# A decoder layer with routed experts: the expert stage joined to the block of the shared part

### What does this kernel compute?

```python
def _L0_ffn_ref(hidden_states, wg, shared_w1, shared_w2, expert_w1, expert_w2):
    TOPK = 8
    NUM_EXPERTS = 64
    FFN = 768
    CAPACITY = 160
    ...
    x = hidden_states.reshape(T, H)
    shared_out = _swiglu(x, shared_w1, shared_w2)
    logits = x.astype(jnp.float32) @ wg.T
    gates = jax.nn.softmax(logits, axis=-1)
    w_topk, idx_topk = jax.lax.top_k(gates, TOPK)
    ...
    buf = jnp.zeros((NUM_EXPERTS, CAPACITY, H), x.dtype).at[se, rank].set(x[st], mode='drop')
    h = jnp.einsum('ech,efh->ecf', buf, expert_w1)
    x1, x2 = jnp.split(h, 2, axis=-1)
    out = jnp.einsum('ecf,ehf->ech', x1 * jax.nn.silu(x2), expert_w2)
    ...
    combined = jnp.zeros((T, H), x.dtype).at[st].add(y)
    return (shared_out + combined).reshape(B, S, H)
```

### Which lines change?

The second block is gone: its programs for the five engines now follow the shared part's in the same block, without the meeting of the engines. SyncE issues the second expert's weight load once the shared weights have been split, and loads the first two experts' token numbers when all scatters have landed. Their gathers no longer wait for the shared part's output to be stored, only for its fourth chunk. The ring of four gathered row buffers now lies in `X`, the buffer that held the layer's input. The late scatters of GpSimd, which ran in a loop and first copied the wanted places and tokens to small buffers, are written out for all 16 sequences and read the tables where they lie.

```diff
+        ffn.close()
+        ffn = ExitStack()
+        RING = 4
+        xg = [X[0:HC, 2 * ROW * i:2 * ROW * (i + 1)].rearrange("p (c r) -> p c r", c=2) for i in range(RING)]
...
         with nc.Block() as block:
             @block.sync
...
                 store(1, 1)
+                eng.wait_ge(w_split, W_SPLITS)
+                eng.dma_start(ew_sb[1][:], ew[1]).then_inc(loaded_ew[1], 16)
...
                 store(NCH - 2, 0)
+                for par in range(2):
+                    eng.wait_ge(scattered[par], 8 * B * TOPK)
+                    eng.wait_ge(late[par], 8 * B * TOPK)
+                load_idx(0, 0)
+                load_idx(1, 1)
                 store(NCH - 1, 1)
-                for par in range(2):
-                    eng.wait_ge(y_st[par], 8 * NCH)
+                experts(eng, body)
...
             @block.tensor
...
                 output(NCH - 1, 1)
...
+                    if n == 0:
+                        eng.wait_ge(y_made, 2 * NCH)
...
+                eng.wait_ge(y_made, 2 * (NCH - 1))
+                turn(0, 0)
+                eng.wait_ge(gated, FT * NCH)
+                experts(eng, body)
+                turn_back(E - 1, 1)
...
             @block.gpsimd
...
-                def body(b, par):
-
-                    reach(eng, late[par], (b - par) * 8 * TOPK)
-                    alone(eng)
-                    pl.tensor_copy(late_now[par][:], slot_idx[:, bass.ds(b * T * TOPK + TOPK, TOPK)]).then_inc(taken, 1)
-                    pl.tensor_copy(late_row[par][:], tokens[:, bass.ds(b * T + 1, 1)]).then_inc(taken, 1)
-                    eng.wait_ge(taken, 2 * b + 2)
-                    alone(eng)
-                    for j in range(TOPK):
-                        scatter(late_now[par][:, j:j + 1], late_row[par][:], late[par])
-
...
-                body(0, 0)
-                body(1, 1)
-                with eng.Fori(1, B // 2) as i:
-                    body(2 * i, 0)
-                    body(2 * i + 1, 1)
+                for b in range(B):
+                    reach(eng, late[b % 2], b // 2 * 16 * TOPK)
+                    for j in range(TOPK):
+                        c = b * T * TOPK + TOPK + j
+                        scatter(slot_idx[:, c:c + 1], tokens[:, b * T + 1:b * T + 2], late[b % 2])
                 for par in range(2):
                     eng.wait_ge(scattered[par], 8 * B * TOPK)
                     eng.wait_ge(late[par], 8 * B * TOPK)
...
-        with nc.Block() as block:
...
+                for par in range(2):
+                    eng.wait_ge(rows_st[par], 8 * B)
+                eng.wait_ge(init_st, 48)
+                eng.wait_ge(y_made, 2 * 3)
                 fetch(0, 0)
                 fetch(1, 1)
+                for par in range(2):
+                    eng.wait_ge(y_st[par], 8 * NCH)
                 experts(eng, body)
```

More of the change, by code:

```diff
@@ L370, in decoder_layer @@
         tail.close()
+        idx = [sb(f"idx{i}", [HC, 2], I32) for i in range(4)]
         ew_sb = [sb("ew0", [P, EW]), arena[:, 0:EW]]
@@ L404, in tile_of @@
             return w[:].rearrange("p k (half f) -> p (k half) f", half=2)[:, :, j * P:(j + 1) * P]
-        late_now = [fsb(f"late_now{i}", [P, TOPK], U32) for i in range(2)]
-        late_row = [fsb(f"late_row{i}", [P, 1], I32) for i in range(2)]
-        taken = sem("taken")
         late = [sem(f"late{i}") for i in range(2)]
@@ L427, in chunks, with experts, uses @@
             body(NCH - 1, 1, True)
+        ffn.close()
+        ffn = ExitStack()
+        RING = 4
+        xg = [X[0:HC, 2 * ROW * i:2 * ROW * (i + 1)].rearrange("p (c r) -> p c r", c=2) for i in range(RING)]
+        xgT = [fsb(f"xgT{i}", [P, K2, CAP]) for i in range(2)]
+        sge = [fsb(f"sge{i}", [P, FT // 2 * CAP]) for i in range(2)]
+        gTe = [fsb(f"gTe{i}", [P, FT * CAP]) for i in range(2)]
+        oTe = [fsb(f"oTe{i}", [P, K2 * CAP]) for i in range(2)]
+        yse = [fsb(f"yse{i}", [HC, 2, C]) for i in range(2)]
+        in_idx = [sem(f"in_idx{i}") for i in range(RING)]
+        fetched = [sem(f"fetched{i}") for i in range(RING)]
+        added = [sem(f"added{i}") for i in range(2)]
+        e_turned, e_copied, e_hid, e_acted, e_gated, e_out, e_summed, e_back, e_scaled = (sem(n) for n in (
+            "e_turned", "e_copied", "e_hid", "e_acted", "e_gated", "e_out", "e_summed", "e_back", "e_scaled"))
+        HALF = FT // 2 * CAP
+        def experts(eng, body):
+            for e in range(RING):
+                body(e, e, e)
+            with eng.Fori(1, E // RING - 1) as i:
+                for k in range(RING):
+                    body(RING * i + k, k, RING + k)
+            for e in range(E - RING, E):
+                body(e, e % RING, e)
+        def uses(e, k):
+            return (e - k) * (16 // RING) + 16
         with nc.Block() as block:
@@ L555, in _, with load_idx, body @@
                     store(2 * i - 1, 1)
-                store(NCH - 2, 0)
+                names = slot_tok.rearrange("(e p c) o -> e p (c o)", c=2, p=HC)
+                def load_idx(e, k):
+                    reach(eng, added[k % 2], (e - k % 2) * 16 - 16 * RING + 32)
+                    eng.dma_start(idx[k][:], names[bass.ds(e, 1), :, :].rearrange("o p c -> p (o c)"))\
+                        .then_inc(in_idx[k], 16)
+                def body(e, k, n):
+                    if n >= 2:
+                        reach(eng, e_out, e - 1)
+                        eng.dma_start(ew_sb[k % 2][:], ew[bass.ds(e, 1), :, :].rearrange("o p n -> p (o n)"))\
+                            .then_inc(loaded_ew[k % 2], 16)
+                    if n < E - 2:
+                        load_idx(e + 2, (k + 2) % RING)
+                store(NCH - 2, 0)
+                for par in range(2):
[3 more added lines that the diff above has]
+                load_idx(1, 1)
                 store(NCH - 1, 1)
-                for par in range(2):
-                    eng.wait_ge(y_st[par], 8 * NCH)
+                experts(eng, body)
             @block.tensor
@@ L799, in _, with turn @@
                 output(NCH - 1, 1)
+                TB = bank[4]
+                def turn(e, k4):
+                    eng.wait_ge(fetched[k4], 2 * uses(e, k4))
+                    reach(eng, e_copied, e)
+                    for k in range(K2):
+                        for c in range(2):
+                            ins = pe.transpose(TB[:, k * CAP + c * HC:k * CAP + (c + 1) * HC],
+                                               xg[k4][:, c, k * P:(k + 1) * P], ident[0:HC, 0:HC])
+                    ins.then_inc(e_turned, 1)
@@ new lines, in turn_back, with body @@
+                def turn_back(e, par):
+                    eng.wait_ge(e_summed, e + 1)
+                    reach(eng, e_scaled, e)
+                    for c in range(2):
+                        for k in range(K2):
+                            ins = pe.transpose(bank[7][0:HC, c * C + k * P:c * C + (k + 1) * P],
+                                               oTe[par][:, k * CAP + c * HC:k * CAP + (c + 1) * HC], ident[:])
+                    ins.then_inc(e_back, 1)
+                def body(e, k4, n):
+                    par = k4 % 2
+                    wa, wb = expert_weights(par)
+                    eng.wait_ge(loaded_ew[par], (e - par) * 8 + 16)
+                    eng.wait_ge(e_copied, e + 1)
+                    for half in range(2):
+                        reach(eng, e_gated, 2 * e + half - 1)
+                        for side in range(2):
+                            for j in range(FT // 2):
+                                f = side * FF + (half * (FT // 2) + j) * P
+                                for k in range(K2):
+                                    ins = pe.matmul(bank[2 * half + side][:, j * CAP:(j + 1) * CAP],
+                                                    wa[:, k, f:f + P], xgT[par][:, k, :],
+                                                    start=(k == 0), stop=(k == K2 - 1))
+                        ins.then_inc(e_hid, 1)
+                        if half == 0 and n >= 1:
+                            turn_back(e - 1, 1 - par)
+                    if n < E - 1:
+                        turn(e + 1, (k4 + 1) % RING)
+                    if n == 0:
+                        eng.wait_ge(y_made, 2 * NCH)
+                    reach(eng, e_summed, e)
+                    for half in range(2):
+                        eng.wait_ge(e_gated, 2 * e + half + 1)
+                        for c in range(K2):
+                            for j in range(half * (FT // 2), (half + 1) * (FT // 2)):
+                                ins = pe.matmul(bank[5 + c][:, 0:CAP], wb[:, j, c * P:(c + 1) * P],
+                                                gTe[par][:, j * CAP:(j + 1) * CAP],
+                                                start=(j == 0), stop=(j == FT - 1))
+                    ins.then_inc(e_out, 1)
@@ L933, in _, with copy, copy_sums, body @@
                 chunks(eng, body)
+                def copy(e, par):
```

(90 more changed lines are left out.)

### What does the profiler show before the change?

The page is one execution under the profiler, slowest core; times in us unless marked ns, Lnnn a source line. Parts: engine busy times, 40 slices in busy tenths (PEclk is TensorE's granted clock), DMA queues, the critical chain, the costliest instruction groups (busy, mean ns, idle before and its releaser), DMA issues. The chain is left out here.

```text
span 1660.3 us, 33557 instructions
## 1 busy us (share of the span) xinstructions
PE 1523.3 (92%) x11794; PEld 1255.6 (76%) x11794; DVE 851.0 (51%) x1935; ACT 727.7 (44%) x1469; POOL 891.7 (54%) x1191
## 2 busy tenths in 40 slices
PE   4799999998977889879999399999999999999996
PEld 2466666655544555458888399999999999999996
DVE  4799999987987999953443111222221122221111
ACT  3488888787966888743332011111111111111111
POOL 5666666632365777657777524444444444444443
PEclk9899999999988999979999799999999999999998
DMA  6434333457586766213210357777777777777774
GB/s 197 127 111 117 112 114 114 116 156 221 171 154 165 178 184 181 75 56 83 51 51 14 97 166 241 257 256 261 261 262 255 220 255 261 261 261 256 252 226 132
DMA packets 107985, 287.66 MB, mean 173 GB/s; under 512 B 28356, under 2 KB 84868, under 8 KB 93412
## 3 DMA queue, kind: packets, MB, share of 16 engines
q1 hardware_dynamic: 81252, 262.51, 48.4%
q0 software_dynamic: 26624, 23.76, 8.5%
HBM read 234.90 MB, written 49.82 MB: 171 GB/s over the span
## 5 line engine op out<-in xcount | busy, mean ns | idle before, releaser
L1498 DVE TENSOR_TENSOR gTe<-bank,sge 128x480 f32<-128x480 f32 x128 | 84.2, 658 | 581.9 <-ACT sge L1474 581.9
L1386 POOL DMA_INDIRECT out<-yse,idx x128 | 184.4, 1441 | 366.5 <-DVE yse L1489 328.5
L1026 DVE TENSOR_REDUCE nm<-bank 128x2 f32<-128x512 f32 x512 | 344.8, 684 | 44.2 <-PE bank L599 42.4
L825 ACT ACTIVATE ex<-bank 128x512 f32<-128x512 f32 x512 | 300.2, 593 | 82.7 <-PE bank L641 81.3
L1474 ACT ACTIVATE sge<-bank 128x480 f32<-128x480 f32 x128 | 73.0, 570 | 394.7 <-PE bank L1429 394.7
L1429 PE MATMUL bank<-xgT,ew 128*128 128x160 f32 x1536 | 226.9, 306 | 7.4 <-DMA ew<-in_ew 6.3
L599 PE MATMUL bank<-kT,qT 99*128 99x256 bf16 x1024 | 201.1, 278 | 30.3 <-DVE nm L1026 27.6
L1429 PEld LDWEIGHTS bank<-xgT,ew 128*128 128x128 f32 x1536 | 217.1, 195 | 11.2 <-issue 8.8
L1429 PE MATMUL bank<-xgT,arena 128*128 128x160 f32 x1536 | 219.5, 299 | 1.8 <-DMA arena<-in_ew 1.8
L641 PE MATMUL bank<-qT,kT 102*128 102x256 bf16 x1024 | 199.5, 277 | 21.7 <-DMA qT<-nmT 13.2
L1429 PEld LDWEIGHTS bank<-xgT,arena 128*128 128x128 f32 x1536 | 211.2, 190 | 2.3 <-issue 2.3
(11 more groups left out here) (165 smaller groups left out, 2172.4 us busy)
## 6 DMA issues: line engine op xcount, KB each, us to landing
ew<-in_ew SPq DMA_DIRECT2D x32, 2304.0 KB, 8.4
arena<-in_ew SPq DMA_DIRECT2D x32, 2304.0 KB, 8.3
stk<-stg SPq DMA_DIRECT2D x96, 256.0 KB, 2.2
qT<-stk SPq DMA_DIRECT2D x96, 256.0 KB
kT<-stk SPq DMA_DIRECT2D x96, 256.0 KB
cx<-in_ctx SPq DMA_DIRECT2D x16, 512.0 KB
rows<-row SPq DMA_DIRECT2D x16, 320.0 KB
xt_dram<-xnT SPq DMA_DIRECT2D x16, 256.0 KB
```

What stands on the lines that cost most here:

```text
L825: a.activation(ex[:, h % (2 * G), :], bank[2 + h % 2][:], ACT.Exp, scale=float(D) ** -0.5)\
L1026: v.tensor_reduce(nm[:, :, h], bank[h % 2][:].rearrange("p (t n) -> p t n", t=T), AX, ALU.max, negate=True).then_inc(max_found, 1)
L1386: pl.indirect_dma_start(out=y, out_offset=bass.IndirectOffsetOnAxis(ap=idx[k][:, c:c + 1].bitcast(U32), axis=0), in_=yse[par][:, c, :], in ...
```

### How fast was the old version?

| | |
|---|---|
| median of 3 runs | 1657.71 us |
| the profiled execution, its own time | 1662.01 us |
| the span of its profile | 1660.3 us |
| PE busy over the span | 1523.3 us (92%) |
| POOL busy over the span | 891.7 us (54%) |
| from 820 to 880 us: PE busy, POOL busy, granted clock | 60.00 us, 44.86 us, 1.00 |
| from 920 to 945 us: the same | 10.15 us, 14.91 us, 0.72 |
| from 945 to 970 us: the same | 15.02 us, 5.46 us, 0.67 |
| from 1000 to 1100 us: the same | 98.79 us, 44.46 us, 1.00 |
| issue of the second expert's weight load | 944.28 us |

### Did it help?

The kernel now needs 1.6% less time.

| | before | after |
|---|---|---|
| median of 4 runs | 1657.56 us (1656.52 to 1659.51) | 1630.29 us (1627.97 to 1635.12) |
| ratio of the two, 95% interval | | 0.9838 (0.9813 to 0.9863) |
| span of the profiled execution | 1660.3 us | 1629.6 us |
| PE busy over the span | 1523.3 us | 1518.0 us |
| POOL busy over the span | 891.7 us | 883.4 us |

The kernel became 27.3 us faster in the medians. A second series of the changed kernel gave 1630.75 us and the ratio 0.9843 (0.9817 to 0.987).

The account below looks back on a forecast made before the run. The prediction took a chain through GpSimd and the DMA queues to hold up TensorE for 24.4 us at the joint; 18.9 us from shortening it plus 1.6 from the faster start made 20.5, giving 1637.2 us, range 1632 to 1645.

Parts of the forecast that it names:

- late scatters end earlier, 16 groups: GpSimd's late scatters: dropping two copies per group saves 0.9 us for each of 16 groups, some 14.4 us.
- last scatter's end to the first names: Between last late scatter and first token numbers: landing and asking for the names cost 3.0 us, as before.
- names to first gather: From asking for the first token numbers to issuing the first gather: 2.9 us, so gathers are issued from about 931.4.
- first gather to rows turned: At the experts' start: second gather follows the first by 1.26 us and lands in 2.8 us, at 935.5.
- turning and copying: Between landed rows and first expert matmul: turning and copying the rows take 1.4 us, as before.
- first expert matmul earlier, sum: Start of the experts: first expert matmul starts near 936.9 us, 18.9 us earlier.
- first 48 expert matmuls faster: First expert's matmuls: no slow start after the shorter pause; gives back up to 2.8 us, of which 1.6 counted.
- The pause: TensorE's wait between shared part and experts: shrinks to some 5 us.
- The moved weight load: Second expert's 2304 KB load, before issued at 944.28 ahead of the gathers, moves forward, so the second gather lands in 2.8 us.
- 6 us: First gathers before the change: their wait ended 6 us after the issue, behind the 2304 KB weight load.
- The expert loop: Loop over the experts: keeps its instructions, waits and loads, TensorE fills it, so the gain stays until the end.
- The way to a slower kernel: Expert loop suffers from moved gather ring and code: 0.4 us for each of 64 experts, 25.6 us, time 1663; slower 0.03.

### Why the prediction missed

The prediction was 1637.2 us, with 1632 to 1645 as the range; the kernel took 1630.29 us. The direction was right, and so was the chain of waits that the change shortens. But the chain was expected to end 5 us behind TensorE's last shared matmul, and it ended with it: the gain of 27.3 us was forecast as 20.5, and the range was missed by 1.7 us.

The main cause of the gain is that TensorE no longer stands idle for 23.0 us between the shared part and the experts. It waited there for a chain: last late scatter (of the token numbers that GpSimd scatters into the experts' table), meeting of all engines between the two program blocks, loading of the first token numbers ("names"), first gathers. The change shortens the chain until it ends when TensorE finishes its shared matmuls (928.01 us) and can turn the first rows (928.13 us). From there TensorE is the limit: with eight scatters left out the last scatter ended over 10 us earlier still (at 909.85 us), and the kernel took 1632.15 us, no less. With the late scatters put back into their loop the kernel took 1648.55 us and paused for 16.4 us; with the two blocks left apart but the scatters written out and the weight load moved it took 1643.64 us and paused for 10.9 us. So neither the scatters nor the joining is the cause alone: each takes away one of two releases that lie close behind each other, the last scatter (939.95 us before) and the stored shared output (its last store issued at 932.1 us), and each alone leaves the other.

Point by point, from the first profiles of the two kernels:

| step | forecast | measured |
|---|---|---|
| late scatters end earlier, 16 groups | 14.4 us | 16.3 us |
| last scatter's end to the first names | 3.0 us as before | 1.2 us |
| names to first gather | 2.9 us | 2.6 us |
| first gather to rows turned | 4.1 us | 4.0 us (8.5 before) |
| turning and copying | 1.4 us | 1.1 us |
| first expert matmul earlier, sum | 18.9 us | 23.2 us |
| first 48 expert matmuls faster | 1.6 us | 2.9 us (9.65 to 6.76) |

- **The step that failed most plainly** is that "landing and asking for the names cost 3.0 us as before". The way through the meeting of the engines was inside those 3.0 us, and the change removes it: 1.2 us are left, in the changed kernel and in the same kernel with the loop of scatters put back. This is worth 1.8 us.
- **The copies were sized rightly, the scatters themselves were left out.** The forecast priced each of 16 groups of late scatters at 0.9 us for its two copies and the wait behind them, 14.4 us. The time between the scatters fell by 14.4 us. But the sum has no term for the scatters: GpSimd was busy with the 136 of them for 140.3 us before and for 138.4 us after. From the routing's last index to the end of the last scatter it is 199.5 us before and 183.3 after. This is worth 1.9 us; why a scatter is shorter was not traced.
- **The pause was expected to shrink to 5 us; it vanished.** So the slow start of the experts vanished whole. The prediction took 1.6 of the 2.8 us that its rows offered for this; 2.9 came. The mean granted clock of those first matmuls was 0.69 after the pause of 23.0 us, 0.75 after one of 10.9, and 1.00 after one of 1.7 and after none. No run had a pause near 5 us, so what the clock would have been there is not shown.
- **The moved weight load** was read rightly. Before, six gathers beside the 2304 KB load took 5.8 us in the median, afterwards 2.6. In the kernel with two blocks and written-out scatters, moving the load alone let the first rows be turned 3.9 instead of 8.9 us after the first gather, and took 5.3 us off the time. The "6 us" that the forecast gives for the wait of the gathers before is near that median; TensorE's wait ended 7.3 us after the second gather was issued and 8.5 after the first. The sum does not use it.
- **The expert loop** did not suffer from its new place: from the first expert matmul to the last scatter-add it took 698.1 us before and 694.0 after, of which 2.9 us are the fast start. The other 1.3 us were not traced to a cause; two profiles of the changed kernel differ by 1.1 us in this stretch.
- **The way to a slower kernel** that the forecast named, 0.4 us more for each of 64 experts because of the moved buffers and code, is refuted by the same numbers.

The chain (4.3 us, its small errors among them) and the clock (1.3 us) account for 5.6 of the 6.8 us by which the gain was larger than forecast. The rest is about the 1.3 us of the expert loop, and no larger than the spread of the runs, which reached 7 us between fastest and slowest for the changed kernel.

What stays open: with the second expert's load issued behind the first names again, the changed kernel took 1639.5 us, 9 us more than it does otherwise. The gathers were slowed there as expected, but TensorE waited only 1.7 us for them in the profile, and 7.6 of the 10.9 us by which this profile is longer lie ahead of the routing's last index, in stages that the edit does not touch. Also open is how much of the joining's gain is the meeting and how much the wait for the stored shared output, as both went together.

### What carries over to other kernels?

Where an engine waits at a joint, list every release that has to come before it goes on, with its time, and not only the last one: the gain of removing the last is capped by the next, here 7.4 us at the joint for scatters that end 19 us earlier. The engine's own end of the work before the joint is the last of these releases, so the gain of shortening the chain is at most the pause. When a meeting of all engines goes, take its cost out of the steps on either side of it, and when a group of instructions is rewritten, compare its busy time as well as the gaps in it. Keep large loads out of the way of the small transfer that the critical engine waits for; once the chain ends before the engine is free, shortening it further gives nothing.

### What did the runs show of the hardware?

- A gather of 80 rows that took 2.6 us to land took 5.3 to 6.0 us (medians of three profiles) when a 2304 KB load had been issued 1.3 to 1.7 us ahead of the first of them, although GpSimd issued the one and SyncE the other.
- The clock can drop without the long pause: the last 72 shared matmuls had a mean granted clock of 0.86 and took 10.1 to 10.2 us in six of the eight profiles, and 0.73 and 11.59 us in the two others (the late weight load, and the changed kernel again), each time behind an idle stretch of 2.85 us. In the profile before, the 72 shared matmuls of the chunk ahead of them, with no idle stretch in front, took 8.80 us at 1.00.
- The slow start after a pause is not in order of the pause's length: the first 48 expert matmuls took 8.21, 8.90, 9.55 and 9.65 us (mean granted clock 0.82, 0.75, 0.70, 0.69) after pauses of 15.7, 10.9, 16.4 and 23.0 us.
- The time at which the routing's last index is written spread from 731.4 to 744.7 us over eight profiles, in stages that no edit touched. That is about half of what this change brought, so a single pair of profiles can show a gain or a loss that is not the edit's.
